# Fused mixture-of-experts kernel: first x block in four tiles, down weights and shared weights loaded from other places, split order changed at both ends of the slots' stage

### What does this kernel compute?

```python
# cond layer: E=8, H=512, M=256; shared expert SM=512
logits = (x @ wt.T + repeat(g @ wg.T)) / 2
topk_w, topk_idx = top_k(softmax(logits), 2);  topk_w /= topk_w.sum(-1)
gp = leaky(einsum('th,ehm->etm', x, w_gate)); up = einsum('th,ehm->etm', x, w_up)
y_all = einsum('etm,emh->eth', gp * up, w_down)
y = sum over k of y_all[topk_idx[k]] * topk_w[k]
y = y + leaky(x @ sw_gate) * (x @ sw_up) @ sw_down
# ffn layer: E=8, 512 -> 512
topw, sel = top_k(y @ Wg.T, 2); topw = softmax(topw)
out = x + sum over k of (y @ We[sel[k]].T + be[sel[k]]) * topw[k]
```

### What does the change do?

The four small loads move from SyncE's queue to ScalarE's. The first x block is loaded as four tiles, each with its own semaphore (borrowed from the last stage, which counts on from 16), and TensorE waits for each tile. The second half of the down weights (two loads of 1 MB) moves from GpSimd, ahead of the gather of slot 16, to SyncE, between the last stores of the shared expert's rows; each waits until the raw weights under it are split, and the raw weights of experts 4, 5 and 6 change places for that. At the stage's start VectorE and ScalarE put the rows of the first slots ahead of some weight splits. In SyncE's list the second load of the shared down weights (part 2) moves up to that of the up weights (part 1), and that of the gate weights (part 0) moves ahead of two stores. At the end of the stage one transfer of the hidden rows comes ahead of the split of the gate weights, which comes a step earlier.

```diff
@@ places of the raw weights
-        raw_at(6, down_at + W_EXPERT)
-        for e in (4, 5):
-            raw_at(e, shared_at + (e - 3) * W_EXPERT // 2)
+        raw_at(4, down_at + W_EXPERT)
+        for e in (5, 6):
+            raw_at(e, shared_at + (e - 4) * W_EXPERT // 2)
@@ SyncE
-            sp.dma_start(small[:, 0, :], wt).then_inc(small_in, 16)
-            sp.dma_start(small[:, 1, :], Wg).then_inc(small_in, 16)
-            sp.dma_start(wg_sb[:, :], wg).then_inc(small_in, 16)
-            sp.dma_start(cond_sb[:, :], cond).then_inc(small_in, 16)
...
-                sp.dma_start(x_in[:, b % XBUF, :, :], x_blocks[X_ORDER[b]]).then_inc(x_loaded[b % XBUF], 16)
+                if b == 0:
+                    for t in range(XB):
+                        sp.dma_start(x_in[:, 0, t, :], x_blocks[X_ORDER[0]][:, t, :]).then_inc(f_x_loaded[t], 16)
+                else:
+                    sp.dma_start(x_in[:, b % XBUF, :, :], x_blocks[X_ORDER[b]]).then_inc(x_loaded[b % XBUF], 16)
...
                 for t in range(XB):
+                    if b == KEPT // XB - 1 and t % 2 == 0:
+                        n = 2 + t // 2
+                        sp.wait_ge(gu_lo, splits_before(6 - n) + 1)
+                        sp.dma_start(down_w[:, 2 * n:2 * n + 2, :, :].rearrange("p e k h -> p (e k) h"),
+                                     w_down[2 * n:2 * n + 2].rearrange("e (k p) h -> p (e k) h", p=P)
+                                     ).then_inc(down_late, 16)
                     store_p(b * XB + t, t % 2)
...
             sp.wait_ge(gu_lo, GU_ALL)
-            load_shared([1])
+            load_shared([1, 2])
...
+            load_shared([0])
             for s in range(last, NS - 3):
                 cond_step(s, s % 2)
-            load_shared([0])
...
             sp.wait_ge(out_done[0], NS)
-            load_shared([2])
@@ GpSimd
-                if s == DOWN_AFTER:
-                    pool.wait_ge(gu_lo, GU_ALL)
-                    for n in range(2, DOWN_LOADS):
-                        load_down(n)
@@ TensorE
-                pe.wait_ge(x_loaded[k % XBUF], 16 * (k // XBUF + 1))
+                if k:
+                    pe.wait_ge(x_loaded[k % XBUF], x_count(k))
                 for t in range(XB):
+                    if k == 0:
+                        pe.wait_ge(f_x_loaded[t], 16)
...
-                        pe.wait_ge(down_loaded, 16 * DOWN_LOADS)
+                        pe.wait_ge(down_loaded, 32)
+                        pe.wait_ge(down_late, DOWN_LATE + 32)
@@ ScalarE
+            act.dma_start(small[:, 0, :], wt).then_inc(small_in, 16)
+            act.dma_start(small[:, 1, :], Wg).then_inc(small_in, 16)
+            act.dma_start(wg_sb[:, :], wg).then_inc(small_in, 16)
+            act.dma_start(cond_sb[:, :], cond).then_inc(small_in, 16)
...
             gu_high(3)
-            gu_high(5)
             act.wait_ge(s_p_done, HALF - XB + 1)
             rows_hi(0, 0, first=True)
+            gu_high(5)
...
-                if s == NS:
+                if s - 1 < NS:
+                    hidden_T(s - 1)
+                if s == NS - 1:
                     act.wait_ge(gu_done, NS)
                     split_shared(1, [0])
-                if s - 1 < NS:
-                    hidden_T(s - 1)
@@ VectorE
             turn_rows(0, 0, first=True)
+            rows_lo(0, 0, 0)
             gu_low(4)
+            turn_rows(1, 1)
             gu_low(3)
-            rows_lo(0, 0, 0)
-            turn_rows(1, 1)
+            rows_lo(0, 1, 1)
             gu_low(5)
-            rows_lo(0, 1, 1)
+            turn_rows(2, 0)
             gu_low(6, counts=GU_AHEAD)
             hidden(0, 0, first=True)
-            turn_rows(2, 0)
```

More of the change, by code:

```diff
@@ L73, in moe_kernel @@
     FD = 4
+    F_X_BEFORE = 16
     DOWN_LOADS = 4
@@ L368, in moe_kernel, with x_count @@
         x_turned = sem("x_turned")
+        def x_count(k):
+            return 16 * (k // XBUF + (k % XBUF > 0))
         x_hi = sem("x_hi")
@@ L384, in moe_kernel @@
         x_stored = sems("x_stored", 2)
-        raw_loaded = {e: (x_loaded[e % 4], 16 * (XBLOCKS // XBUF) + 32 * (1 + e // 4)) for e in range(E - 1)}
+        raw_loaded = {e: (x_loaded[e % 4], x_count(XBLOCKS + e % 4 - XBUF) + 32 * (1 + e // 4)) for e in range(E - 1)}
         raw_loaded[7] = gu_loaded, 32
         slot_loaded = (small_in, 64), (x_loaded[3], 64)
+        down_late, DOWN_LATE = gu_loaded, 32
         gu_hi = sem("gu_hi")
@@ L496, in moe_kernel @@
         LO_STEPS = {9: 0, 10: 7, 11: 1, 14: 2}
-        DOWN_AFTER = 16
         def splits_before(e):
@@ L519, in last_x_count @@
         def last_x_count(k):
-            return all_turns(HALF, k % FD, FD) + 16 * (k // FD + 1)
+            return F_X_BEFORE + all_turns(HALF, k % FD, FD) + 16 * (k // FD + 1)
         assert LAST_LOADS >= NF - F_TO
@@ L2035, in output @@
                 j = f - R_FROM[n]
-                dve.wait_ge(f_x_loaded[b], turns(f, b, FD))
+                dve.wait_ge(f_x_loaded[b], F_X_BEFORE + turns(f, b, FD))
                 x_rows = fin_x[:, b, :]
```

### Where does the old version spend its time?

The page is one execution under the profiler, slowest core; times in us unless marked ns, Lnnn a source line. Parts: engine busy times, 40 slices in busy tenths (PEclk is TensorE's granted clock), DMA queues, the critical chain, the costliest instruction groups (busy, mean ns, idle before and its releaser), DMA issues.

```text
span 1101.8 us, 18368 instructions
## 1 busy us (share of the span) xinstructions
PE 999.3 (91%) x4720; PEld 767.1 (70%) x4721; DVE 615.0 (56%) x1001; ACT 310.2 (28%) x588; POOL 336.2 (31%) x460
## 2 busy tenths in 40 slices
PE   7999999499999999999979999999899999999900
PEld 5778887366666666666658888888687887888700
DVE  5767645445555555555446554765565544666534
ACT  4412224233333333333342222332311111111100
POOL 0000023423333332000026531121333336767175
PEclk9999999689999999999999999999999999999955
DMA  8711256868787878333358884444754457999897
GB/s 314 257 42 39 77 191 209 266 209 269 233 254 235 249 237 256 110 110 107 110 200 288 268 253 142 135 135 123 232 170 144 147 169 244 322 320 312 266 287 241
DMA packets 144312, 225.10 MB, mean 204 GB/s; under 512 B 15225, under 2 KB 76153, under 8 KB 144137
## 3 DMA queue, kind: packets, MB, share of 16 engines
q1 hardware_dynamic: 113880, 125.38, 34.1%
q0 software_dynamic: 28368, 95.44, 28.7%
q10 hardware_dynamic: 2016, 3.67, 1.0%
HBM read 145.79 MB, written 78.64 MB: 204 GB/s over the span
## 4 chain that ended last, share of the span: by engine, by line
PE 78%; DMA 10%; POOL 5%; DVE 3%; issue 3%; ACT 1%; SPq 1%; ACTq 0%; POOLq 0%; DVEq 0%
PE ps_gu L1055 28%; PE ps_o L1055 22%; PE ps_o L1152 11%; DMA x_slots<-gather_ring 3%; POOL last_z L813 3%; PE ps_hT L973 2%; PE ps_gu L973 2%; PE ps_xT L973 2%; PE ps_yT L973 2%; POOL gather_ring L813 1%; PE ps_o L1002 1%; PE ps_r L1030 1%; PE ps_yT L1191 1%; PE ps_o L1103 1%; PE ps_r L1191 1%
## 5 line engine op out<-in xcount | busy, mean ns | idle before, releaser
L1055 PE MATMUL ps_gu<-gu_w,rows_T 128*128 x852 | 242.3, 434 | 7.1 <-DVE rows_T L1825 6.0
L1055 PE MATMUL ps_o<-ffn_w,rows_T 128*128 x936 | 237.3, 402 | 3.9 <-DVE rows_T L1825 2.6
L1055 PEld LDWEIGHTS ps_gu<-gu_w,rows_T 128*128 128x128 f32 x852 | 163.9, 193 | 74.7 <-issue 41.2
L1055 PEld LDWEIGHTS ps_o<-ffn_w,rows_T 128*128 128x128 f32 x936 | 170.5, 189 | 40.9 <-issue 5.5
L813 POOL DMA_INDIRECT gather_ring<-in_x,idx x71 | 72.3, 1018 | 285.9 <-DMA x_slots<-gather_ring 169.9
L1152 PE MATMUL ps_o<-down_w,hid_T 128*128 x284 | 137.4, 607 | 13.2 <-DMA down_w<-in_L_cond_w_down 12.4
L1825 DVE TENSOR_TENSOR rows_T<-ps_xT,rows_T 128x512 fp32r<-128x512 f32 x126 | 86.8, 689 | 87.9 <-ACT rows_T L1366 87.5
L1366 ACT ACTIVATE rows_T<-ps_xT 128x512 fp32r<-128x512 f32 x126 | 75.8, 602 | 115.2 <-PE ps_xT L973 103.1
L2010 DVE TENSOR_TENSOR res<-ps_o,bias 128x512 f32<-128x512 f32 x78 | 53.9, 691 | 90.3 <-PE ps_o L1055 74.6
L1055 PE MATMUL ps_gu<-sh_w,rows_T 128*128 128x512 f32 x384 | 98.9, 403 | 2.5 <-DVE sh_w L1650 1.9
L1055 PE MATMUL ps_gu<-x_T,sh_w 128*128 128x512 f32 x384 | 91.2, 391 | 0.0
(11 more groups left out here) (189 smaller groups left out, 1287.2 us busy)
## 6 DMA issues: line engine op xcount, KB each, us to landing
ffn_slots<-res SPq DMA_DIRECT2D x78, 256.0 KB, 2.5
rows<-x_slots SPq DMA_DIRECT2D x284, 64.0 KB
cond_slots<-res SPq DMA_DIRECT2D x71, 256.0 KB, 2.9
x_slots<-gather_ring POOLq DMA_DIRECT2D x35, 512.0 KB, 5.4
x_in<-in_x SPq DMA_DIRECT2D x8, 1024.0 KB, 7.7
we_raw<-in_L_ffn_We SPq DMA_DIRECT2D x32, 256.0 KB, 4.3
gu_raw<-in_L_cond_w_gate SPq DMA_DIRECT2D x8, 512.0 KB, 4.2
down_w<-in_L_cond_w_down POOLq DMA_DIRECT2D x4, 1024.0 KB, 9.7
```

The costliest lines, as they stand in the source:

```text
L1055: ins = pe.matmul(dst, lhs(l, c), rhs(r, c), start=n == 0, stop=n == len(steps) - 1)
```

### How fast was the old version?

| what | value |
|---|---|
| time, median of 3 | 1103.94 us (1102.81 to 1105.77) |
| profiled execution, time and span | 1103.5 us, 1101.8 us |
| PE busy | 999.3 us, 91% |
| DVE busy | 615.0 us, 56% |
| POOL busy | 336.2 us, 31% |
| ACT busy | 310.2 us, 28% |
| mean granted TensorE clock | 0.962 |
| DMA | 225.10 MB, mean 204 GB/s |

### What was predicted before the run?

The prediction took TensorE, busy 91% of the span, to bound the kernel. Its terms, -2.5 - 9 - 1 - 1.5 + 3.5 - 2 - 2.5, summed to -15 us, giving 1089 us, range 1081 to 1099.

### Did it help?

| | before | changed |
|---|---|---|
| time, median of 9 | 1103.97 us (1101.36 to 1108.61) | 1095.82 us (1092.7 to 1098.32) |
| profiled execution, time and span | 1103.5 us, 1101.8 us | 1097.7 us, 1096.0 us |

What follows compares the result with a forecast made beforehand.

Steps and rivals of the forecast that it cites:

- The bound: Whole kernel: TensorE, busy 91% of the span, bounds it, so the change can only win where TensorE waits.
- The start: Kernel start: first x block issued about 1.4 us earlier, its first quarter landing well before the whole; 2.5 us gained.
- The down weights: Entry of the slots' stage: second half issued some 15 us earlier, removing 9 of TensorE's 12.4 us wait.
- -1.5 us for a warm TensorE: Stage entry: four matmuls run cold after the stall, 3.78 us against 1.72 later; 1.5 us gained.
- the third term: Stage entry: the new order shortens two waits on the low half of the rows, 6.0 us together, by 1 us.
- stalled stores: Rival: 2 MB ahead of slot loads, and two shared loads, starve TensorE, stores stall; about 1106 us, slower 0.03.
- The new split order: Stage entry: two TensorE waits on the low half of the rows, 6.0 us together, shortened by 1 us.
- The shared pair: Ahead of the slot loads: a second megabyte of shared weights adds about 4 us to landing; 3.5 us charged.
- The exit: End of the slots' stage: 2 us gained on the x rows wait, 2.5 us on the shared down weights load.
- -2 us for x rows: Stage exit: the 3.5 us wait for x rows loses about 2 us, gate weights being asked for earlier.
- -2.5 us for the shared down weights: Stage exit: their 5.98 us load leaves the chain; TensorE hides part, so 2.5 us gained.

### Why the prediction had the direction and half of the size

The forecast was 15 us faster, 1089 us in a range of 1081 to 1099; it came to 8.2 us faster, 1095.82 us.

**Main cause.** The kernel is faster because two large loads no longer stand in front of what TensorE needs next. The second half of the down weights is asked for some 15 us earlier (the first of its two loads at 194 us, where it was 210): with these loads alone back on GpSimd the kernel took 1102.57 us and was no faster than before (ratio 1.0, 0.9973 to 1.0028, against 0.992, 0.9904 to 0.9936). And the shared gate weights no longer stand directly ahead of the x rows: with that load alone put back the kernel took 1100.59 us (ratio 0.9978, 0.9953 to 1.0002), and the exit of the stage was 13.6 us again instead of 8.6. Against them works the pair of shared loads: with the shared down weights asked for late again, and nothing else altered, the kernel took 1088.38 us (ratio 0.9869, 0.9832 to 0.9906). By its trace the new order of the splits works against them too.

**The bound.** The forecast held that only TensorE's waits count. That held. Between the two profiled spans lie 5.8 us: +2.3 up to the last product of the first shared part, -4.6 from there to the first down product, +1.5 to the last gate product, -4.7 to the first product with the shared weights again, and -0.3 after it. Of the first, 0.7 us lie ahead of the shared expert's first product. The other 1.6 us lie behind it and are not the change's: from that product on the stretch took 142.5 us in four of the eight profiles (the two kernels and six variants of the changed one), the one before among them, and 143.9 to 144.1 in the four others, in which TensorE's granted clock fell behind a wait of the routing (0.88 in the mean from 76 to 90 us, against 1.00). The third holds two things, 2.5 us gained by a warm TensorE behind the first down product and about 4 lost beside the shared pair.

**The start, forecast at -2.5 us: missed.** The x tiles are there earlier, but TensorE first waits for the small tensors, to 5.00 us instead of 3.39, and then turns the second block more slowly (1.94 us for eight turns, against 1.13; the profile gives a granted clock of 1.00 for both, so it doesn't show the reason). The first product of the shared expert starts at 46.2 us in the mean of six profiles with the new start, at 46.6 and 46.2 us in two with the old one. With the old start put back the kernel took 1097.54 us, ratio 0.9943 against 0.992 with overlapping intervals, so a small gain isn't excluded. Single profiles with the new start have it at 45.1 to 47.3 us, the two latest being those in which the second block's turns took 1.94 us, the two earliest those with 1.07 and 1.44. The failed step: an earlier first turn was taken as an earlier end of the stage. The time won was lost to the later small tensors, which the forecast named but gave no price, and, in the changed kernel's profile and some others, to a second block turned more slowly, for which it had no term.

**The down weights, forecast at -9 us and -1.5 us for a warm TensorE: right by themselves, too large beside the new split order.** Before, the first down product came 33.2 us after the last shared product and was cold (granted clock 0.65), which cost another 2.5 us (3.78 instead of 1.72 us, and 3.25 instead of 2.80 in the product behind it). After, it came at 28.6 us, and warm: 7.1 us gained, where 11.5 had been forecast for the whole entry (the third term is the 1 us of the split order). TensorE's waits there fell from 18.4 us (12.4 for the down weights, 6.0 for the low half of rows) to 13.3 (8.5 for slot 1's rows, 4.4 for slot 0's hidden rows, 0.4 other). With the early load and the old split order they were 9.3 us and the first down product came after 23.9 us, 9.3 us sooner than before: the size that had been forecast for the load. So, as far as single profiles show, what failed is the sum: it took the load and the order as two gains to be added, and together they gave 4.6 us. The forecast did see the slot loads queue behind the 2 MB, and named stalled stores as the way to a slower kernel, but its sum had no term for them. One took 7.29 us behind such a load, and ScalarE, in order, had slot 1's rows behind the copy that waited for it. With the stores put ahead they took 2.03 us, but slot 2's rows then took 9.30 us and the stretch stayed at 28.3 us, so between these two places of the 2 MB in the queue only the one who waits changed.

The Trainium skill, "DMA: Bandwidth & Descriptors", section "Queues, rings and completion order", says that each DMA engine takes the descriptors of one ring in ring order. The traces agree with it: a store of 256 KB took 7.29 us behind the first load of 1 MB and 2.03 us ahead of it.

**The new split order, forecast at -1 us: wrong in sign by the trace.** It puts the rows of the first slots ahead of some weight splits on VectorE and ScalarE. It does start slot 0 without the old wait (2.82 us before), and beside a late down load the first down product came after 31.7 us instead of 33.2, though single profiles scatter by more than that. But beside the early load it hurts: it puts the split of expert 6 and slot 0's hidden rows behind the turn of slot 2's rows, which land late. With the old order put back in the changed kernel the first down product came after 23.9 us instead of 28.6, and the kernel took 1092.01 us (ratio 0.9899, 0.9869 to 0.9929, an interval that overlaps that of the changed kernel, so the times alone leave the cost open). The failed step: the order was read for slot 0 alone, not for what stands behind the slot whose load is late.

**The shared pair, forecast at +3.5 us: near in size, partly by luck.** The second megabyte was to add about 4 us to the slot load; it added 2.2 (10.10 us instead of 7.91). TensorE waited 3.4 us instead of 1.1, and the rest came from a lower clock, for which there was no term (4.56 us for twelve matmuls instead of 3.07, with a granted clock of 0.91 from 240 to 260 us instead of 1.00): 3.8 us together, and 3.5 to 6.3 over the six profiles with the pair. Taking one load away made the stretch 4.4 us shorter.

**The exit, forecast at -2 us for x rows and -2.5 us for the shared down weights: right in sum by luck, wrong in its parts.** The stretch fell from 13.3 to 8.6 us. All of it is the place of the load of the gate weights. This term was undersized because the whole wait of 3.5 us went, and because the cold matmuls behind it (3.65 us for four instead of 1.99) were not counted. That the earlier place of the shared down load brought anything isn't shown: with it late, ScalarE waited 4.9 us for it, TensorE hardly did, and the rest of the kernel was 1.0 us longer, where this part scatters by 4 us between profiles. The failed step: a load of 5.98 us on the chain was taken as TensorE's time. For the move of this one load the price beside the slots and the gain at the exit were forecast at +1 us together; taking it back gave 7.4 us in the medians and 5.6 by the ratios. The two profiles show 4.4 us in the stretch beside the pair, but the changed kernel's, 327.0 us, is the shortest of six with the pair; against their mean, 328.6, it is 6.0. What is left over is within the scatter.

### What carries over to other kernels?

A prefetch has two prices, who waits for it now and who stands behind it in its queue; before a 1 MB load is moved, list the next small loads and stores of that queue, and the engines that stand in order behind each of them. Gains at the same place are not to be added up before each has been tried beside the other: here an order of work that seemed to help a little beside a late load hurt beside an early one. A load that lies on the chain that ended last is worth only as much as the bounding engine waits at that point: look for its own wait before moving the load. When work is reordered around late data, nothing that the bounding engine needs soon should stand behind the instruction that waits for that data.

### What did the runs show of the hardware?

- A wait cost more than itself. In the kernel before, behind 12.4 us of waiting, four down matmuls took 3.78 us at a granted clock of 0.65, and 1.72 at 1.00. With the load of the shared gate weights put back, behind 3.6 us at the exit, they took 3.43 us (mean granted clock from 545 to 560 us 0.77). In the changed kernel slot 1's gate product, behind 8.5 us, took 5.48 us for twelve (0.54 from 200 to 210 us), against 2.80.
- An earlier start of TensorE did not reliably bring faster turns earlier. With turns from 7.9 us on, eight took 1.97 us in the first block and 1.13 in the second. With turns from 6.0 us on they took 1.90 and then 1.94, and in the five other profiles with this start 1.90 and then 1.07 to 1.94. The profile gives a granted clock of 1.00 from 5 to 17 us in both kernels, so here that row doesn't show what slowed them.
- The routing has a wait of 2.5 us in all eight profiles. From 76 to 90 us, the stretch around and behind it, the mean granted clock was 1.00 in four of them (the kernel before, and the changed one with its old start, with the gate load late, and with the old split order) and 0.88 in the four others. What decides it wasn't found. It is worth 1.4 to 1.6 us: from the shared expert's first product on, the first shared part took 142.5 us in the former four and 143.9 to 144.1 in the latter.
